# First stage and attention of a transformer layer in one block, with routing spread over the first chunks

### Which function is being tuned?

```python
x = L0_attn_hidden_states                    # (32, 256, 128)
xn = _layernorm(x, axis=-1)
x = x + attn_and_mlp(xn) + ffn(xn)

# attn_and_mlp: 16 heads of 8, causal, q, k, v through rank-48 factors
x1 = _layernorm(xn, ln1_g, ln1_b)
Q = einsum('bsd,dhr,hre->bhse', x1, q_U, q_V) + q_b      # K, V alike
attn = softmax(where(causal, Q @ K.T * scale, -1e9))
h = xn + (attn @ V) @ out_U @ out_V + out_b
return h + gelu(_layernorm(h, ln2_g, ln2_b) @ fc1_U @ fc1_V + fc1_b) @ fc2_U @ fc2_V + fc2_b

# ffn: 9 experts, the two best of each token
probs = softmax(einsum('bsh,he->bse', xn, Wr))
topk_w, topk_idx = top_k(probs, 2)           # weights divided by their sum
hidden = silu(xn @ Wg[e]) * (xn @ Wu[e])
out = sum over e of weight * hidden @ Wd[e]
```

### What does the change do?

The two blocks become one. The buffers of the first stage lie in words that attention or the experts use later. Inside the loop over the 16 chunks the first two transposed chunks stay on the chip; q and k of chunks 0 and 1, v of chunk 0, three of the four stacking rounds and seven max units of chunk 0 are made in the loop. The router product is turned round: the router matrix (32 columns) is the stationary side, tokens are the moving side with 128 columns, four tiles in four groups of columns; a copy and a transpose bring the scores back. One of four tiles of the second normalisation goes to GpSimd. The routing steps on VectorE become links: four go between the last max units, the rest in the slots of chunk 0 and three in chunk 1; their counting matmuls go in slots 4, 7 and 9 of chunk 0. Rows of a chunk are scattered in the chunk after it, those of the last two both in the last chunk. Experts' weights are loaded one expert a chunk from chunk 3. The first nine of 17 fills of the slot list are issued once x is loaded, the other eight in chunk 0.

```diff
-        prepare(nc, locals())
-        attention(nc, locals())
+        first_and_attention(nc, locals())
         experts_and_mlp(nc, locals())
...
+        under_probs = Room(probs[:].rearrange("p n c -> p (n c)"))
...
+        xn_made = [under_probs.take([TPC, P]) for _ in range(2)]
+        xnr = [under_probs.take([TPC, P]) for _ in range(2)]
+        xt_made = [under_probs.take([CHUNK]) for _ in range(2)]
+        by_expert = [under_probs.take([P]) for _ in range(2)]
...
+        Q_AT, K_AT, V_AT = (3, 7), (4, 8), 6
+        MAX_AT = 9
+        LOOP_MAX = chunks - MAX_AT
...
+                store_xn(0)
+                store_xn(1)
+                for c in range(chunks):
+                    if c >= 2:
+                        store_xt(c)
+                    if c + 2 < chunks:
+                        store_xn(c + 2)
+                    if c == V_AT - 1:
+                        sp.wait_ge(cleared, 1)
+                        stack_q(at(0, 0), 0)
+                    if c == V_AT:
+                        stack_q(at(0, 0), 1)
+                    if c == V_AT + 2:
+                        sp.wait_ge(v_done, 1)
+                        load_xt(at(0, 2))
+                    if c == Q_AT[1] + 3:
+                        sp.wait_ge(other_cleared, 1)
+                        stack_q(at(0, 1), 0)
+                    if c in (chunks - 2, chunks - 1):
+                        sp.wait_ge(xn_stored[c % 2], 16)
+                        load_xn(at(0, c % 2))
                 stack_max(at(0, 0), 0)
-                sp.wait_ge(other_cleared, 1)
-                stack_q(at(0, 1), 0)
+                for k in range(2):
+                    sp.wait_ge(xn_stored[k], 16 * chunks // 2)
...
+                pool.wait_ge(ln_ready, 1)
+                for c in range(chunks):
+                    if c >= 2:
+                        pool.wait_ge(xt_turned, c - 1)
+                    tile = c * TPC + TPC - 1
+                    pool.tensor_scalar(xnr[c % 2][:, TPC - 1, :], x_all[:, tile, :], mean[:, tile:tile + 1], both_rstd[:, tile:tile + 1],
+                                       ALU.subtract, ALU.mult).then_inc(xnr_pool, 1)
...
+                    add_bias(p)
+                    if first:
+                        for k in range(FILLS_LATE):
+                            if k > 0:
+                                after_scores(p, UNITS // TPC * k // 2)
+                            fill(FILLS - FILLS_LATE + k)
+                        after_scores(p, UNITS // TPC * STACK_AT)
+                        stack_k(at(half, d + 2), 0)
+                        return
+                    if p.index == 1:
+                        pool.wait_ge(slots_ready, 1)
+                        pool.wait_ge(zero_filled, 16 * FILLS)
+                    number_rows(at(half, d - 1))
                     for col in range(2 * TPC):
 
                         if col > 0:
-                            pool.wait_ge(scores_done, 2 * UNITS * p.index + UNITS // TPC * col)
-                            pool.sem_inc(scatter_started, 1)
-                        scatter(p, col)
+                            after_scores(p, UNITS // TPC * col // (2 if last else 1))
+                        scatter(at(half, d - 1), col)
                         if col == STACK_AT and two_ahead:
 
                             stack_k(at(half, d + 2), 0)
-
-                stack_k(at(0, 0), 0)
-                stack_k(at(0, 0), 1)
-                pool.memset(q_stack[1].bitcast(F32), 0.0).then_inc(other_cleared, 1)
-                stack_k(at(0, 1), 0)
+                    if last:
+                        number_rows(p)
+                        for col in range(2 * TPC):
+                            after_scores(p, UNITS + UNITS // TPC * col // 2)
+                            scatter(p, col)
...
+                def copy_by_expert(c):
+                    act.wait_ge(routed_t, c + 1)
+                    if c >= 2:
+                        act.wait_ge(logits_ready, c - 1)
+                    act.copy(by_expert[c % 2], score_ps[c % 2][:, 0:P]).then_inc(by_expert_ready, 1)
...
+                act.wait_ge(xn_ready, 1)
+                normalise_again(0)
+                act.wait_ge(xn_ready, 2)
+                normalise_again(1)
+                copy_xt(0)
+                for c in range(chunks):
+                    if c + 2 < chunks:
+                        act.wait_ge(xn_ready, c + 3)
+                        normalise_again(c + 2)
+                    for k in range(2):
+                        if c == Q_AT[k] + 1:
+                            act.wait_ge(bias_ready, 4)
+                            high_q(at(0, k), 1 - k)
+                        if c == K_AT[k] + 1:
+                            high_k(at(0, k), k)
+                    if c + 1 < chunks:
+                        copy_xt(c + 1)
+                    copy_by_expert(c)
...
+                def score(c):
+
+                    pe.wait_ge(xt_ready, c + 1)
+                    if c >= 2:
+                        pe.wait_ge(logits_copied, c - 1)
+                    for t in range(TPC):
+                        last = pe.matmul(score_ps[c % 2][32 * t:32 * t + 32, 0:P], w_router, xt_of(c)[:, t * P:(t + 1) * P], start=True, stop=True,
+                                         skip_group_check=True)
+                    last.then_inc(routed_t, 1)
+
+                def score_back(c):
+                    pe.wait_ge(by_expert_ready, c + 1)
+                    pe.transpose(score_ps[c % 2][:, P:2 * P], by_expert[c % 2], ident[:]).then_inc(logits_ready, 1)
+
+                def count_tiles(bank):
+                    pe.wait_ge(gap_ready, 1)
+                    for e in range(EXPERTS):
+                        last = pe.matmul(free_ps[bank][0:tiles, e:e + 1], chosen[:, :, e], ones[:, 0:1], start=True, stop=True)
+                    last.then_inc(tile_counted, 1)
...
+                        if slot == 4 and first:
+                            count_tiles(1)
+                        if slot == 7 and first:
+                            count_all(1)
+                            count_half(1, 0)
+                        if slot == 9 and first:
+                            count_half(1, 1)
...
+                turn(0)
+                turn(1)
+                score(0)
+                for c in range(chunks):
+                    if c + 2 < chunks:
+                        turn(c + 2)
+                    if c + 1 < chunks:
+                        score(c + 1)
+                    score_back(c)
+                    if c == Q_AT[0]:
+                        pe.wait_ge(bias_ready, 4)
+                        project_q(at(0, 0), 1, None, None)
+                    if c == K_AT[0]:
+                        project_k(at(0, 0), 0, None, None)
+                    if c == V_AT:
+                        project_v(at(0, 0), 1, q_split, 1)
+                    if c == Q_AT[1]:
+                        project_q(at(0, 1), 0, k_split, 1)
+                    if c == K_AT[1]:
+                        project_k(at(0, 1), 1, v_ready, 1)
+                    if c >= MAX_AT:
+                        max_unit(at(0, 0), c - MAX_AT)
...
+                for m in range(LOOP_MAX, EARLY):
...
+                routing = routing_links()
+                EARLY_LINKS = {m: 1 for m in range(UNITS, EARLY)}
+                LINKS = ({0: 2, 1: 2, 2: 2, 3: 2, 5: 1, 6: 1, 7: 1, 8: 2, 9: 2, 10: 1, 11: 1, 12: 1, 13: 1, 14: 1, 15: 1, 16: 1, 17: 1, 18: 1, 19: 1, 20: 1,
+                          21: 1, 22: 1, 23: 1}, {3: 1, 5: 1, 7: 1})
...
+                        if x < 2:
+                            for _ in range(LINKS[x].get(slot, 0)):
+                                next(routing)
...
+                normalise_x(0)
+                normalise_x(1)
+                normalise_x(2)
+                for c in range(chunks):
+                    if c + 3 < chunks:
+                        normalise_x(c + 3)
+                    copy_logits(c)
+                    if c == Q_AT[0] - 1:
+                        add_biases()
+                    for k in range(2):
+                        if c == Q_AT[k] + 1:
+                            low_q(at(0, k), 1 - k)
+                        if c == K_AT[k] + 1:
+                            low_k(at(0, k), k)
+                    if c == V_AT + 1:
+                        dve.wait_ge(v_cleared, 1)
+                        copy_v(at(0, 0), 1)
+                    if c > MAX_AT:
+                        take_max(at(0, 0), c - MAX_AT - 1)
                 for b in range(2):
 
                     dve.sem_inc(h_stored[b], 16)
-                dve.memset(q_stack[0][:, 0:GROUPS // 2].bitcast(F32), 0.0).then_inc(cleared, 1)
-                low_q(at(0, 0), 1)
-                low_k(at(0, 0), 0)
+                for m in range(LOOP_MAX - 1, EARLY):
+                    for _ in range(EARLY_LINKS.get(m, 0)):
+                        next(routing)
```

(129 more changed lines are left out.)

980 lines of the change are left out of this document (438 added, 542 removed).

### What did one profiled run look like?

One profiled execution on the slowest core, in us unless ns is written; L12 is line 12 of the kernel. 1 busy time (PEld: TensorE's weight loads), 2 busy tenths in 40 slices (PEclk: granted clock), 3 DMA queues, 4 the chain that ended last, 5 costly groups with the idle time before them and its releaser, 6 DMA issues. The chain is left out here.

```text
span 1086.7 us, 25509 instructions
## 1 busy us (share of the span) xinstructions
PE 998.2 (92%) x7780; PEld 795.0 (73%) x7812; DVE 713.5 (66%) x3239; ACT 564.2 (52%) x1285; POOL 387.7 (36%) x509
## 2 busy tenths in 40 slices
PE   0697479999999999999999996999999999999997
PEld 0696255666666666666666664999999999999886
DVE  6254566777777777777777784455555555458887
ACT  0372025655565655565565566555555555564442
POOL 1003542434433434443434432354444544441010
PEclk9655659999999999999999999899999999999999
DMA  8569542444444444544544421422222222218784
GB/s 245 185 225 363 138 81 70 109 111 96 114 108 111 118 103 97 121 104 103 121 107 93 98 61 36 120 62 62 72 64 61 62 74 63 80 41 257 223 226 135
DMA packets 146754, 128.17 MB, mean 118 GB/s; under 512 B 18560, under 2 KB 128512, under 8 KB 146624
## 3 DMA queue, kind: packets, MB, share of 16 engines
q1 hardware_dynamic: 117344, 72.45, 24.7%
q0 software_dynamic: 17808, 47.35, 16.4%
q10 hardware_dynamic: 11472, 6.75, 2.3%
HBM read 57.68 MB, written 43.13 MB: 93 GB/s over the span
## 5 line engine op out<-in xcount | busy, mean ns | idle before, releaser
L1200 DVE CUSTOM_DVE_ANT_0 att_masked_st<-att_m_ps,att_mask_st 128x128 bf16<-128x128 f32 (+1 forms) x1024 | 312.2, 354 | 109.1 <-PE att_m_ps L915 70.1
L1105 ACT ACTIVATE att_probs<-att_t_ps 128x512 f32<-128x512 f32 x384 | 229.2, 598 | 190.7 <-PE att_t_ps L939 141.3
L833 POOL DMA_INDIRECT slot_x<-att_xs,att_slot_now x128 | 128.1, 1001 | 265.8 <-PE att_t_ps L939 166.1
L1431 POOL DMA_INDIRECT y_scratch<-moe_y,moe_row_now x136 | 131.1, 964 | 153.6 <-issue 82.7
L1679 DVE TENSOR_TENSOR moe_hidden<-moe_gate,moe_up_ps 128x352 f32<-128x352 f32 x136 | 70.9, 521 | 111.1 <-issue 82.1
L1508 PE MATMUL moe_y_ps<-w_down,moe_hidden_t 128*128 (+1 forms) x816 | 114.0, 276 | 1.4 <-issue 1.1
L1606 ACT ACTIVATE moe_gate<-moe_gate_ps 128x352 f32<-128x352 f32 x136 | 63.0, 463 | 94.6 <-PE moe_up_ps L1491 94.6
L939 PE MATMUL att_t_ps<-att_mask_ts,att_ident_b 128*128 128x256 bf16 (+1 forms) x352 | 111.3, 316 | 0.0
L1508 PEld LDWEIGHTS moe_y_ps<-w_down,moe_hidden_t 128*128 128x128 f32 (+1 forms) x816 | 101.8, 191 | 3.1 <-issue 3.0
L1200 DVE DVE_READ_ACCUMULATOR2_ANT att_row_max<- 128x1 f32 x1024 | 85.3, 83 | 0.2
L938 PE MATMUL att_t_ps<-even_stack,att_k_stack 97*128 97x512 f32 x192 | 81.3, 424 | 3.4 <-DMA even_stack<-att_neg_max 3.3
(11 more groups left out here) (257 smaller groups left out, 2170.2 us busy)
## 6 DMA issues: line engine op xcount, KB each, us to landing
slot_x<-prep_blank POOLq DMA_DIRECT2D x17, 516.0 KB, 12.9
moe_x<-slot_x SPq DMA_DIRECT2D x34, 258.0 KB
att_xs<-xn_scratch SPq DMA_DIRECT2D x32, 256.0 KB
att_k_stack<-att_k_hi POOLq DMA_DIRECT2D x64, 128.0 KB
mlp_rows<-y_scratch POOLq DMA_DIRECT2D x16, 512.0 KB, 5.5
xn_scratch<-prep_xn SPq DMA_DIRECT2D x16, 256.0 KB, 2.6
xt_scratch<-prep_xt SPq DMA_DIRECT2D x16, 256.0 KB, 2.1
att_xt<-xt_scratch SPq DMA_DIRECT2D x16, 256.0 KB, 2.9
```

The lines of the kernel that those rows point to most:

```text
L833: pool.indirect_dma_start(env["slot_x"][:], bass.IndirectOffsetOnAxis(ap=slot_now[c.parity][:, col:col + 1], axis=0), xs[c.parity][:, t, k ...
L1105: act.activation(probs[:, m % PT, :], t_ps[m % 2][:], ACT.Exp).then_inc(exp_done, 1)
L1200: last = dve.tensor_tensor_reduce(out=masked_st[m % 2][:, part], in0=m_ps[m % 2][:, part], in1=mask_st[:, SEQ - width:], scale=1.0, scalar ...
L1431: pool.indirect_dma_start(env["y_dram"][:], bass.IndirectOffsetOnAxis(ap=row_now[q.parity][:, t:t + 1], axis=0), y[c.parity][:], None).the ...
```

### What were the times without the change?

| | us |
|---|---|
| median of three runs (1087.90 to 1090.06) | 1088.07 |
| the profiled execution's own time | 1088.45 |
| its span | 1086.7 |
| PE busy / DVE busy / ACT busy / POOL busy | 998.2 / 713.5 / 564.2 / 387.7 |

### What did the forecast say?

TensorE's order was taken to bound the start: first score 24 us earlier, 9 us given back in chunk 0, net 15 us, 1073; half of some 16 us from a rising clock gave 1065 us, range 1050 to 1081.

### What happened to the run time?

About level: a run takes 0.42% less time than it did.

| | before | with the change |
|---|---|---|
| median of 20 runs | 1088.89 us | 1083.89 us |
| lowest and highest run | 1087.03 to 1092.02 | 1078.39 to 1092.40 |
| the profiled execution's own time | 1088.45 | 1078.99 |
| its span | 1086.7 | 1076.9 |

The ratio is 0.9958, interval 0.9943 to 0.9973: a gain of 0.42%, or 4.6 us; the medians differ by 5.0. The runs now spread over 14 us where they spread over 5, and the profiled execution is one of the quick ones.

A forecast was written before the change was run, and what follows sets the result against it.

The forecast's parts named there:

- The folding should end near the same 51 to 53 us.: Before the router loop: folding starts earlier but output and MLP matrices now come ahead, so it ends at 51 to 53 us.
- About 3.1 us a chunk at the low clock, 50 us for sixteen: TensorE in the router loop: 128-column router product, 1.9 us, plus a transpose back; before, about 2.45 us a chunk.
- the first score near 132 us: Chunk 0's first attention score after loop, projections, max units, four routing links and the maximum: 24 us earlier than 156.51.
- may rise within the loop: TensorE's clock, 0.50 throughout the old router loop, may rise with 128-column matmuls, saving some 16 us more.
- half of 16 us taken: Half the possible saving from a higher clock in the router loop was counted, moving the forecast from 1073 to 1065 us.
- its way to a slower kernel: SyncE's stacking copies hold back loop stores and VectorE's links stall chunk 0's early slots: 26 us against 24, 1090 us; slower 0.04.
- I charge 9 us: Chunk 0: some 17 us of VectorE routing links, eight awaited by slot 4's counting matmuls, give back 9 us.
- the 32 that were forecast: Gain at the start, up to the first score: 24 us earlier, plus half of some 16 us from the clock.

### Why was the prediction wrong?

The forecast was 1065 us, range 1050 to 1081; measured were 1083.89 us, ratio 0.9958. The direction was right, the size five times too large: a gain of 24 us was forecast and one of 5 came.

**The main cause.** The forecast ended its account with chunk 0, and took the later chunks to run as before, at about 31.7 us each: it put them at nothing. They did not run as before. The change also loads one expert's weights (0.54 MB) in each of chunks 3 to 11, on SyncE's queue, right ahead of the 16 KB copy of the negated row maxima that the next chunk's first score needs. That copy then let TensorE go 4.7 us after its issue, where 2.3 us were enough before, and after one such wait, of 2.7 us, TensorE ran at the lower of its two clocks, 1.2 GHz, for about 7 us. The nine chunks took 300.7 us in one trace and 303.5 in another, against 290.5 before. With the same loads issued one step earlier in the same queue they took 291.4 us, and the kernel went from 1087.2 to 1076.0 us on the same chip. That is over half of the 19 us of gain that are missing. The code of the change had the five loads in their place; the step that failed is the one not taken, to follow the copy on the path behind them.

The Trainium skill, page "DMA: Bandwidth & Descriptors", section "Queues, rings and completion order", says that one issuer's copies run on the rings of the same 16 engines, and that a copy's semaphore increment lands only after every earlier write of that engine. The traces fit this: a small copy behind 0.5 MB of weights took 4.7 us to be seen, 0.6 us after the last part of the weights had landed, and with the weights 8.6 us of issuing ahead of it the wait shrank to 0.94 us. They do not separate it from the copy having only a share of the engines while the weights moved.

**"The folding should end near the same 51 to 53 us."** The loop's first transpose came at 49.7 us, against 51.2. Right.

**"About 3.1 us a chunk at the low clock, 50 us for sixteen"; the first score near 132 us.** The first score came at 118.8 us, 37.7 us earlier than before, not 24. The router product was mis-sized: its eight matmul records took 0.66 us at the low clock and 0.43 at the high one, not 1.9. The price was taken from the value projection, the same count and moving width on all 128 columns of the array, which takes 1.06 us at the high clock; the router's stand in four groups of 32 columns. The trace shows the four groups at work together: their records start 7 ns apart and last 0.42 us each, where those of the value projection start 0.21 us apart. A smaller slip stands beside it: 24.8 us for 10.6 chunks are 2.34 us of TensorE each, and 2.45 is the length of a turn; it changes little.

**The clock "may rise within the loop", half of 16 us taken.** It rose after about 5 us of the loop and fell again at the first of three stalls of 8.0, 2.9 and 4.5 us. By the trace these were the stacking rounds on SyncE's queue (12 copies, 8.5 to 9.2 us each) ahead of the loop's stores: the product waited for a copy by ScalarE, and that for a store. No run changed this. The forecast had named that only as its way to a slower kernel. The loop still did better than forecast.

The Trainium skill, page "TensorE: Matmul & The Clock Gate", section "Part 1: The HAM clock gate", says that the low clock is the idle state and activity releases it. The trace agrees in direction: 0.50 after the stalls, 1.00 in unbroken attention. But after the stop of 3.5 us in chunk 0 it stayed low for about 17 us in which TensorE had no stop worth a microsecond.

**"I charge 9 us" for the routing links, VectorE's routing steps in the slots of chunk 0.** Chunk 0 grew by 12.5 us, from 36.8 to 49.3, and chunks 1 and 2 together by 3.0. Moving the counting matmuls to later slots took chunk 0 to 44.8 us: some 4 us were a stop of 3.5 us and the clock behind it. The median went from 1087.2 to 1083.0 us, a step that the noise nearly covers, and chunks 1 and 2 gave a part back. Most of the rest is a term that the forecast put at nothing. It let TensorE wait for the links ahead of the counting matmuls, but did not count those matmuls, which moved into chunk 0 with the routing: 7.6 us of TensorE there, and 5.7 with the later slots. In chunk 1 TensorE waited 2.9 us for VectorE with its three links; without them, with all routing ahead of chunk 0, that chunk took 32.0 us. That kernel took 1094.3 us, so the spreading itself earns 7 us.

**The sum.** In the profiled execution: 37.7 us earlier, then 12.5 + 3.0 + 10.2 + 1.5 + 0.8 us back (chunk 0; chunks 1 and 2; 3 to 11; 12 to 14; the rest), which leaves 9.7 us (the spans differ by 9.8). So 5.7 us more than the 32 that were forecast came from the start, and 3.5 more than the 9 went in chunk 0. The median is 5 us above that execution. With weights earlier and counting later together the kernel took 1069.9 us, ratio 0.980, which is inside the range that was forecast for the change. What makes single runs of the change differ by up to 14 us is settled only in part: two traces 9.2 us apart shared a first score within 0.7 us, and differed by 2.8 us in the chunks with weights, by 1.7 in chunks 1 and 2, where the clock fell after a wait in one and not in the other, and by 3.6 us behind the start of the last chunk, in the experts and the MLP, for a reason that stays open.

### What carries over to other kernels?

When work moves to another queue or another stage, list for every new load which small copy follows it in that queue, and whether the busiest engine waits for that copy; here 16 KB behind half a megabyte were seen 0.6 us after the last of it. When a wait moves off the busiest engine, ask also whether its own work moves into the stage: the counting matmuls cost chunk 0 more than the stop ahead of them. An early stage that is taken off the path pays only if the later stages keep their pace, so compare the stages of the two traces one by one before the total is believed. Waits of 2.7 and 3.5 us on TensorE cost more than themselves here, since the clock stood at half for about 7 and 17 us after them.

### What did the runs show of the hardware that was not expected?

Eight matmul records that each use 32 of the array's columns, with 128 columns of moving data, took 0.43 us at the high clock and 0.66 at the low one; the four that use different columns started 7 ns apart. A value projection, eight records of the same moving width on all columns, took 1.06 and 2.08 us.

After a stop of 3.5 us in chunk 0 TensorE's clock was at the lower level for about 17 us, though the engine was busy all through it (stop and stretch together, 126 to 147 us: mean 0.60, 17.5 of 21 us busy); after one of 2.7 us it was low for about 7 us. After one of 1.63 us, in the second trace of the changed kernel, the mean over 7 us was 0.76; after one of 0.94 us it was 1.00. Stops of about 2.2 us went either way. After the same stop of 2.20 us in chunk 1 the mean over 7 us was 1.00 in one trace of the changed kernel and 0.75 in the other; after one of 2.23 us, with the counting later, it was 1.00, and after one of 2.25 us, with all routing ahead of chunk 0, 0.76.

In the router loop of before, with nine-column matmuls, the clock stayed at 0.50 for 26 us with 24.8 us busy; in the loop of the change, with 128-column ones, it rose after about 5 us. The two loops differ in more than that, and no run separates it.
